# Expert choice: first layer in row tiles of 64, gate in column tiles, batches turned in pairs, weighted experts added on GpSimd

**Trace summary.** One profiled execution on the slowest core, in us unless ns is written; L12 is line 12 of the kernel. 1 busy time (PEld: TensorE's weight loads), 2 busy tenths in 40 slices (PEclk: granted clock), 3 DMA queues, 4 the chain that ended last, 5 costly groups with the idle time before them and its releaser, 6 DMA issues. The chain is left out here.

```text
span 5032.6 us, 586133 instructions
## 1 busy us (share of the span) xinstructions
PE 4736.6 (94%) x271220; PEld 3953.7 (79%) x271220; DVE 1809.5 (36%) x4639; ACT 1948.7 (39%) x7566; POOL 787.1 (16%) x624
## 2 busy tenths in 40 slices
PE   8979998999997999999999999999999997999999
PEld 6766665444444999999999999999999996777777
DVE  5755555888885111111111111111111112455554
ACT  3421111223322444444444444444444443444454
POOL 1113332222221000000000000000000001444444
PEclk9989998999997999999999999999999998999999
DMA  1110000000000000000000000000000000000000
GB/s 41 41 31 1 0 0 10 8 9 9 9 7 19 5 5 5 5 5 5 5 5 5 5 5 5 5 5 5 5 5 5 5 5 24 19 15 18 15 18 11
DMA packets 112170, 50.86 MB, mean 10 GB/s; under 512 B 99901, under 2 KB 100862, under 8 KB 112110
## 3 DMA queue, kind: packets, MB, share of 16 engines
q1 hardware_dynamic: 110222, 48.17, 4.3%
q10 hardware_dynamic: 1888, 1.87, 0.1%
HBM read 30.68 MB, written 19.27 MB: 10 GB/s over the span
## 5 line engine op out<-in xcount | busy, mean ns | idle before, releaser
L1022 PE MATMUL bank<-rn_h,rn_w_hh 128*32 128x8 f32 x200960 | 2408.5, 179 | 85.8 <-ACT rn_h L1147 78.2
L1022 PEld LDWEIGHTS bank<-rn_h,rn_w_hh 128*32 128x32 f32 x200960 | 2130.7, 111 | 120.8 <-ACT rn_h L1147 113.3
L1147 ACT ACTIVATE rn_h<-bank 128x16 f32<-128x16 f32 x6280 | 1151.8, 183 | 1470.8 <-PE bank L1022 1231.5
L1022 PE MATMUL bank<-rn_h,rn_w_up 128*32 128x32 f32 x25120 | 597.9, 201 | 0.0
L1135 DVE COPY rn_late<-rn_h 128x64 f32<-128x64 f32 x784 | 145.4, 185 | 1094.8 <-ACT rn_h L1147 1094.8
L1118 DVE TENSOR_TENSOR rn_fc<-bank,rn_fc_bias 64x64 f32<-64x64 f32 x393 | 85.1, 216 | 1206.6 <-PE bank L1050 1206.6
L1244 PEld LDWEIGHTS bank<-ep_m_w,ep_m_hT 128*112 128x112 f32 x3584 | 383.8, 179 | 75.7 <-issue 66.8
L1022 PEld LDWEIGHTS bank<-rn_h,rn_w_up 128*32 128x32 f32 x25120 | 434.2, 110 | 4.2
L783 PE MATMUL bank<-ec_w_down,ec_hT 128*112 128x512 f32 x896 | 405.1, 600 | 29.2 <-DVE ec_weighted L904 29.2
L164 POOL MEMSET n_minus_half<- 112x8 f32 x4 | 0.4, 104 | 2674.3 <-POOLq L946 2631.4
L1295 ACT ACTIVATE ep_m_hT<-bank,ep_m_b 128x448 f32<-128x448 f32 x448 | 280.7, 633 | 287.1 <-PE bank L1236 265.2
(11 more groups left out here) (186 smaller groups left out, 4693.2 us busy)
## 6 DMA issues: line engine op xcount, KB each, us to landing
rn_rnn_x<-normed_turned SPq DMA_DIRECT2D x787, 8.0 KB, 1.9
wa_x<-in_x SPq DMA_DIRECT2D x28, 448.0 KB, 4.5
normed_turned<-ec_xT_rnn SPq DMA_DIRECT2D x28, 224.0 KB, 2.7
rnn_out<-rn_fc SPq DMA_DIRECT2D x392, 16.0 KB
ep_rnn<-rnn_out SPq DMA_DIRECT2D x28, 224.0 KB, 2.7
out<-ep_result SPq DMA_DIRECT2D x28, 224.0 KB, 2.3
ec_w_down<-in_ffn_w_down SPq DMA_DIRECT2D x1, 512.0 KB, 3.9
rn_w_hh<-in_rnn_w_hh SPq DMA_DIRECT2D x2, 256.0 KB, 2.9
```

The costliest lines, as they stand in the source:

```text
L1022: return pe.matmul(dst.rearrange("p t b -> p (t b)"), weights, moving, start=start, stop=False, skip_group_check=True, tile_position=(0, Q ...
L1147: act.activation(h[layer][:, :, s % STEP_LOOP], sums[layer][s // GROUP % 2][:, :, s % GROUP], ACT.Tanh)\
```

**Starting point.**

| what | value |
|---|---|
| median time of 3 runs | 5032.09 us (5030.96 to 5034.8) |
| time of the profiled execution | 5034.42 us |
| its span in the profile | 5032.6 us |
| TensorE busy | 4736.6 us (94% of the span) |
| VectorE busy | 1809.5 us (36%) |
| ScalarE busy | 1948.7 us (39%) |
| GpSimd busy | 787.1 us (16%) |
| expert products (L783), first to last start | 851.5 to 1582.7 us |
| recurrence, first to last product with its input (L1022) | 1610.3 to 4220.0 us |

**Reference program.**

```python
# first layer's expert block: x is (8 * 3136, 64)
H = gelu(xf @ W1 + b1)                       # 64 -> 256
probs = softmax(H @ Wg + bg)                 # 256 -> 8 experts
assign = argmax(probs)
for e in range(8):
    y = H @ Wd[e] + bd[e]                    # 256 -> 64
    out = out + where(assign == e, probs[:, e] * y, 0.0)
h = h + out
# second layer: two stacked tanh recurrences over the 3136 tokens, on layernorm(h)
p = x @ W_ih.T + b_ih + b_hh
for t in range(3136): s = tanh(p[t] + s @ W_hh.T)
h = h + (s2 @ fc_w.T + fc_b)
# then a block of 8 experts of which each token takes two
```

**Modification.** In expert choice the first layer's weights lose their zero rows: the two halves of a tile's rows are used as two row tiles of 64, one for even batches and one for odd ones. The gate's product uses 8 columns in place of 64, and its 112 tokens fall into two column tiles (64 and 48). The output for the recurrence is turned in pairs of batches (four turns in place of eight), so it is stored with 128 partitions, the recurrence loads each group of steps with two transfers in place of one, and reads it with a strided pattern; the last stage adds the recurrence's output in that order of batches. VectorE only multiplies by the gates; GpSimd adds the experts of two batches at a time as a tree (512, 256 and 128 columns). The parts of the pipeline are cut smaller and interleaved, and the choice runs one step earlier.

```diff
-        w1 = [sb(f"w1_{which}", [PW, HID]) for which in ("even", "odd")]
+        w1 = sb("w1", [PW, HID])
         b1 = sb("b1", [128, KH])
-        w_gate = sb("w_gate", [128, KH, B * EXPERTS])
+        w_gate = sb("w_gate", [128, KH, EXPERTS])
...
-        weighted = [sb(f"weighted{p}", [TB, EXPERTS, C]) for p in range(2)]
-        chosen = sb("chosen", [TB, BC])
-        xT_rnn = [sb(f"xT_rnn{p}", [C, TB, B]) for p in range(2)]
+        weighted = [sb(f"weighted{p}", [TB, 2, EXPERTS, C]) for p in range(2)]
+        four, two = sb("four", [TB, 2, 4, C]), sb("two", [TB, 2, 2, C])
+        chosen = [sb(f"chosen{p}", [TB, BC]) for p in range(2)]
+        xT_rnn = [sb(f"xT_rnn{p}", [PW, TB, PAIRS]) for p in range(2)]
+        HALVES = ((0, C), (C, TB))
...
             def store(i, par):
-                sp.wait_ge(rnn_copied, i * 2 + 2)
-                sp.dma_start(block_cols(xt, i, TB * B), xT_rnn[par][:].rearrange("c t b -> c (t b)"))\
+                sp.wait_ge(rnn_copied, i + 1)
+                sp.dma_start(block_cols(xt, i, HALF_TOK), xT_rnn[par][:].rearrange("c t b -> c (t b)"))\
                   .then_inc(stored[par], 16)
...
-            def hid(i, par):
-                if is_first(i):
-                    pe.wait_ge(loaded, 8 * 16)
+            def hid(i, par, m):
+                if is_first(i) and m == 0:
+                    pe.wait_ge(loaded, 7 * 16)
                 pe.wait_ge(turned_copied, i + 1)
-                for n in range(2 * KH):
-                    m, side = n // 2, n % 2
-                    wait_count(pe, h_ready, i, 2 * KH, n - 1)
-                    pe.matmul(p_h[n % 2][:, 0:HALF_TOK], w1[side][:, m * 128:(m + 1) * 128], xT[par][:],
-                              start=True, stop=True).then_inc(h_mm, 1)
+                wait_count(pe, h_ready, i, 2 * KH, 2 * m)
+                pe.sem_inc(begun, 1)
+                for side in range(2):
+                    rows = slice(side * C, side * C + C)
+                    mm = pe.matmul(p_h[side][:, 0:HALF_TOK], w1[rows, m * 128:(m + 1) * 128], xT[par][rows],
+                                   start=True, stop=True, tile_position=(side * C, 0))
+                mm.then_inc(h_mm, 1)
...
-            def experts(i, par):
-                for b in range(B):
-                    if b == B // 2:
-                        turn_gates(i, par)
+            def experts(i, par, first, last):
+                for b in range(first, last):
                     wait_count(pe, weighted_ready, i, B, b - 1)
                     for m in range(KH):
                         mm = pe.matmul(p_e[b % 2][0:TB, :], tokens_of(par, m, b), w_down[:, m],
                                        start=(m == 0), stop=(m == KH - 1))
                     mm.then_inc(expert_mm, 1)
+
+            def bias(i, par):
...
+                wait_former(pe, gates_copied, i, ago=1)
                 for b in range(B):
                     for m in range(KH):
-                        mm = pe.matmul(p_gate[0:TB, b * EXPERTS:(b + B) * EXPERTS], tokens_of(par, m, b),
-                                       w_gate[:, m], start=(m == 0), stop=(m == KH - 1))
+                        for lo, hi in HALVES:
+                            mm = pe.matmul(p_gate[lo:hi, b * EXPERTS:(b + 1) * EXPERTS],
+                                           tokens_of(par, m, b)[:, lo:hi], w_gate[:, m], start=(m == 0),
+                                           stop=(m == KH - 1), skip_group_check=True, tile_position=(0, lo))
                 mm.then_inc(gate_mm, 1)
 
-            def turn_rnn(i, par, half):
+            def turn_rnn(i, par):
 
                 pe.wait_ge(norm_rnn.xn_ready, i + 1)
-                wait_count(pe, rnn_copied, i, 2, half)
-                for b in range(B // 2):
-                    at = (half * B // 2 + b) * C
-                    mm = pe.matmul(p_rnn[0:C, b * TB:(b + 1) * TB], norm_rnn.xn[:, par, at:at + C], ident[0:TB, 0:TB],
-                                   start=True, stop=True)
-                mm.then_inc(rnn_turned, 1)
-
-            pipeline(pe, [(1, hid), (2, experts), (3, lambda i, par: turn_rnn(i, par, 0)), (1, gate), (0, turn),
-                          (3, lambda i, par: turn_rnn(i, par, 1))], NBLK)
+                wait_former(pe, rnn_copied, i, ago=1)
+                for p in range(PAIRS):
+                    tr = pe.transpose(p_rnn[:, p * TB:(p + 1) * TB], norm_rnn.xn[:, par, p * PW:(p + 1) * PW],
+                                      ident[0:TB, 0:TB])
+                tr.then_inc(rnn_turned, 1)
+
+            hid_part = lambda m: lambda i, par: hid(i, par, m)
+            some = lambda first, last: lambda i, par: experts(i, par, first, last)
+            pipeline(pe, [(1, hid_part(0)), (2, some(0, 2)), (1, hid_part(1)), (2, some(2, 4)), (2, turn_gates),
+                          (1, gate), (2, some(4, 6)), (3, turn_rnn), (2, some(6, B)), (2, bias), (0, turn)], NBLK)
...
-            def copy_rnn(i, par, half):
-                act.wait_ge(rnn_turned, i * 2 + (half + 1))
-                if half == 0:
-                    wait_count(act, stored[par], i, 8, -8 * par)
-                b0 = half * B // 2
-                act.activation(xT_rnn[par][:, :, b0:b0 + B // 2].rearrange("c t b -> c b t"),
-                               p_rnn[0:C, 0:HALF_TOK].rearrange("c (b t) -> c b t", b=B // 2), ACT.Copy)\
+            def copy_rnn(i, par):
+                act.wait_ge(rnn_turned, i + 1)
+                wait_count(act, stored[par], i, 8, -8 * par)
+                act.activation(xT_rnn[par][:].rearrange("c t b -> c b t"),
+                               p_rnn[:, 0:HALF_TOK].rearrange("c (b t) -> c b t", b=PAIRS), ACT.Copy)\
                    .then_inc(rnn_copied, 1)
 
-            pipeline(act, [(1, gelu), (2, exp), (2, copy_gates), (3, lambda i, par: copy_rnn(i, par, 0)),
-                           (0, copy_turned), (3, lambda i, par: copy_rnn(i, par, 1))], NBLK)
+            pipeline(act, [(1, gelu), (2, copy_gates), (1, exp), (3, copy_rnn), (0, copy_turned)], NBLK)
...
-            def weigh(i, par):
-                def sum_experts(b):
-                    dve.wait_ge(weighted_ready, i * B + (b + 1))
-                    dve.tensor_reduce(chosen[:, b * C:(b + 1) * C], weighted[b % 2][:].rearrange("p e c -> p c e"),
-                                      X, ALU.add).then_inc(chosen_ready, 1)
-
-                wait_former(dve, added, i, 2, ago=1)
-                for b in range(B):
+            def weigh(i, par, first, last):
+                for b in range(first, last):
                     dve.wait_ge(expert_mm, i * B + (b + 1))
-                    wait_count(dve, chosen_ready, i, B, b - 1)
-                    dve.tensor_tensor(weighted[b % 2][:], p_e[b % 2][0:TB, :].rearrange("p (e c) -> p e c", e=EXPERTS),
+                    wait_count(dve, folded, i, 12, b // 2 * 3 - 5)
+                    dve.tensor_tensor(weighted[b // 2 % 2][:, b % 2],
+                                      p_e[b % 2][0:TB, :].rearrange("p (e c) -> p e c", e=EXPERTS),
                                       gates[par][:, b * EXPERTS:(b + 1) * EXPERTS].unsqueeze(2)
                                       .broadcast_to([TB, EXPERTS, C]), ALU.mult).then_inc(weighted_ready, 1)
-                    if b:
-                        sum_experts(b - 1)
-                sum_experts(B - 1)
-
-            def add(i, par):
+
+            def add_bias(i, par):
                 h = block_cols(hidden, i)
                 dve.wait_ge(bias_mm, i + 1)
                 dve.tensor_tensor(h, h, p_bias[0:TB, :], ALU.add).then_inc(added, 1)
-                dve.wait_ge(chosen_ready, i * B + B)
+
+            def add_chosen(i, par):
+                h = block_cols(hidden, i)
+                dve.wait_ge(folded, i * 12 + 12)
                 dve.wait_ge(added, i * 2 + 1)
-                dve.tensor_tensor(h, h, chosen[:], ALU.add).then_inc(added, 1)
+                dve.tensor_tensor(h, h, chosen[par][:], ALU.add).then_inc(added, 1)
...
+            weigh_some = lambda first, last: lambda i, par: weigh(i, par, first, last)
+            pipeline(dve, [(3, add_chosen), (3, settle), (3, norm_rnn.bind_centre(dve)), (2, weigh_some(0, 1)),
+                           (0, norm.bind_centre(dve)), (2, weigh_some(1, 2)), (3, norm_rnn.bind_sum(dve)),
+                           (2, weigh_some(2, 3)), (0, norm.bind_sum(dve)), (2, weigh_some(3, 4)), (1, choose),
+                           (2, weigh_some(4, 6)), (1, make_gates), (2, weigh_some(6, B)), (2, add_bias)], NBLK)
 
         @block.gpsimd
         def _(pool):
             norm.gpsimd_setup(pool)
             norm_rnn.gpsimd_setup(pool)
-            pipeline(pool, [(3, norm_rnn.bind_square(pool)), (0, norm.bind_square(pool)),
-                            (3, norm_rnn.bind_scale(pool, rnn_turned, 2)), (0, norm.bind_scale(pool, turned))], NBLK)
+
+            def fold(i, par, p):
+
+                pool.wait_ge(weighted_ready, i * B + (2 * p + 2))
```

(71 more changed lines are left out.)

**Outcome.** Run time went up by 0.72%.

The changed kernel takes 5067.57 us (median of 4 runs, 5065.47 to 5074.81), the kernel before 5032.37 us in the runs beside it. The ratio is 1.0072 (95% interval 1.0055 to 1.0089): 0.7% slower, where a gain of 1.6% was forecast. The profiled execution's span is 5073.0 us, before 5032.6 us.

What follows compares the result with a forecast made beforehand. GpSimd's loop in expert choice, about 23 us a block, was to be the limit, just above TensorE. From 26.0 to 23.1 us over 28 blocks saves 81 us, less some drain: 4950 us, range 4908 to 4992.

Steps and rivals of the forecast that it cites:

- expert choice would fall from 26.0 to 23.1 us a block: Expert choice, per block: 2.9 us saved, times 28 blocks 81 us, less a few us of longer drain.
- the gate: Expert choice on TensorE: 3.4 us a block, estimated at 2 with short loads and 8 columns.
- both sides of the first layer: Expert choice on TensorE: two sides side by side save about 3 us a block, including the wait for the Gelu.
- the turns: Expert choice on TensorE: turns for the recurrence fall from 2.0 to 0.6 us a block.
- the expert products were to stay at 14 us a block: Expert choice on TensorE: the expert products keep their 14 us a block.
- The savings that the forecast names for TensorE: Gate, first layer, turns and the 1.0 us weighting wait; said to leave 20 to 21 us a block, nearer 22 with handovers.
- GpSimd's adds: Expert choice on GpSimd: three adds come to 2.3 us a pair of batches, 9.2 us a block.
- VectorE's centring: At each step's start GpSimd waits some 4 us more while VectorE adds the result, centres and weighs.
- its loop: GpSimd's loop in expert choice: about 23 us a block, becoming the limit just above TensorE.
- some 2 us of handovers: Expert choice on GpSimd: handovers bring its block to about 19 us, before the 4 us wait for VectorE.
- the two loads of the recurrence have steps of slack and should cost nothing: Recurrence: loading each group by two transfers was claimed to add no time.
- The rival named: Recurrence: strided input slows input products (261.6 us) 1.6 times, adding 157 us, kernel about 5110 us; chance of slower 0.05.

**Why the prediction was wrong.**

**The stage that was changed: right in kind, under-sized.** The forecast was that expert choice would fall from 26.0 to 23.1 us a block and save 81 us in all; it fell from 26.1 to 22.5 us, the expert products take 629.0 us in all in place of 731.2, and the recurrence starts 111 us earlier. The estimates for TensorE were close: the gate 2.0 us a block in the trace (2 forecast), both sides of the first layer 2.05 us plus 0.9 us of waiting for the copy before them (5.2 us before with the wait, so 2.2 us saved where 3 were forecast), the turns 0.55 us (0.6 forecast). One term did not hold: the expert products were to stay at 14 us a block and are busy 15.6. The savings that the forecast names for TensorE, 1.4, 3, 1.4 and 1.0 us, would leave 19.2 us of 26.0, not the 20 to 21 it states. GpSimd's adds cost 2.45 us a pair (2.3 forecast), and it waits 3.8 us a block for VectorE's centring (65.3 us in 17 blocks; 4 forecast).

**GpSimd was not the limit.** The forecast let its loop end last at 23 us, with some 2 us of handovers between its instructions. Those handovers are nearly nothing: over 67 pairs of batches the second add waits 5.3 us in all and the third 6.7 us. In a steady stretch of 130 us (1130 to 1260 us) GpSimd is busy 97.14 us and TensorE 121.80, whose expert products wait only 1.0 us for weighted results in 380 us. TensorE stays the busiest engine. It also runs at a lower mean clock: the granted clock of the stretch is 0.96 (before 1.00), that is, mostly at 2.4 GHz with short falls to 1.2 GHz, and the expert products are busy 15.6 us a block in place of 14.4. Between 860 and 1431 us the trace has fifteen such falls of 3.4 us; the kernel before has none between 851 and 1571 us. Each of the fifteen begins at the end of the gate's 64 instructions of 8 columns or at most three expert instructions behind them, though not every block has one. One of them: first a window that holds it (us, busy us and instructions of TensorE, its weight loads, VectorE, ScalarE and GpSimd, then the granted clock, 0.50), then TensorE's instructions at its start (start us, us, what ran and how often):

```profile
1242.90:1246.30 3.40, 3.40 (x5) 1.23 (x6) 2.91 (x6) 0.26 (x1) 3.24 (x5) 0.50 0.00 0
1240.87 2.00 PE L802 MATMUL bank<-ec_w_gate,ec_hT 128*64 128x8 f32 x64 [0.44 <-ACT ec_gatesT L846]
1242.80 5.38 PE L785 MATMUL bank<-ec_w_down,ec_hT 128*112 128x512 f32 x8
```

Eight expert instructions in a row take 3.69 us at the full clock and 5.38 us here, 1.69 us more. Fifteen falls at that price are 25 us, an estimate from this one fall. No run changed the gate alone, so it is not shown that its short products bring the falls.

**The step that failed: "the two loads of the recurrence have steps of slack and should cost nothing".** They have the slack: TensorE waits 0.4 us in 2762 us for loads to land. The recurrence takes 153 us more all the same, 2762.5 in place of 2609.7, and this is the main cause of the measured outcome. Every load of 64 rows is followed, some 300 ns after its issue ends, by a pause of about 130 to 155 ns in TensorE's stream of products (at one place of the loop 101 to 116 ns), whether or not its data is waited for. The change doubles those loads from two to four in eight steps. With the two loads of a group merged into one transfer and all else as in the changed kernel, the kernel took 4923.58 us, and the recurrence fell from 2762.5 to 2608.8 us. With each load of the kernel before issued a second time into a tile that nobody reads, its recurrence rose from 2609.7 to 2748.6 us. Without the 153 us the changed kernel would stand at about 4915 us, inside the forecast range of 4908 to 4992: the stage's own gain, 30 us larger than forecast, was not what put the forecast out.

**Why so small a pause counts.** The two layers of the recurrence take turns: 32 products of one run while ScalarE makes the tanh of the other. A product group that ends late makes its tanh late and the next group with it. On average over the rounds, the time between two tanh at the place of the second load goes from 427 to 617 ns, 190 ns for a pause of 154. The two pauses more in each round add 390 ns to 6615 ns; 392 rounds make 152 us, the 153 measured.

**The rival named was not it.** The way to a slower kernel was given as a strided reading that slows the input products, at about 5110 us. Those products are busy 261.9 us against 261.6 before, and the merged transfer keeps the strided reading at full speed. The kernel did become slower, by 0.7% to 5067.57 us, through the recurrence as feared, but by another mechanism; a chance of 0.05 was too small for a path that had not been looked into.

**It is not the number of transfers, nor their pieces.** With each load of the kernel before cut into two of 32 rows, five transfers in a round in place of three, the kernel took 4936.6 us, 1.9% less than before, and eight steps 6.38 us in place of 6.62. In the changed kernel, loads of 32 rows and 64 bytes, nine transfers in a round, gave 4846.61 us, 3.8% under the kernel before (5038.28 us beside it): the gain of the stage and the pauses of the old loads on top. Each load of the kernel before cut by steps into two of 64 rows and 64 bytes, read contiguously, gave 5174.15 us. The rows of a transfer decide, of the sizes tried: 64 rows pause TensorE with pieces of 64 and of 128 bytes, 32 rows don't with either; 128 pieces in one transfer bring pauses of about the size of one of 64.

The Trainium skill's page "SBUF — State Buffer", in "Who interferes with whom", says of the access of engines to SBUF, the memory that their tiles lie in, that "DMA never contends with a compute engine". No run here shows which part of the core the pause comes from. What they do show is that issuing a transfer can hold up a compute engine that needs none of its data: 153 us here for two loads more in each round. Where that sentence is read as "a transfer off the path is free", the measurement decides against it.

What stays open is the mechanism. The pause comes some 300 ns after the end of the issue and before the load's first packets, which in the kernel before move 0.77 us after the issue has ended, so it is not their traffic. Nor is it a matter of the wait for them. The traces record no packet of the queues that carry instructions between 2000 and 4000 us, in any of the eight kernels, so no recorded fetch of instructions over those queues stands behind it; whether the pause lies elsewhere in how instructions reach TensorE was not tried. In these loads the issue grows with the rows (316 ns for 32, 473 ns for 64), so the runs do not tell a cause in the rows from one in the length of the issue. The store of 64 rows in each round is followed by a slower stretch as well, 108 to 137 ns in all eight kernels, and no run tried it with fewer rows.

**What to carry to other kernels.**

A transfer that is off the path with microseconds of slack is not free where an engine runs a tight chain of short instructions: count the transfers in the loop and their rows, and compare the same stretch of that engine's instructions with and without one. In such a loop, fewer transfers of 64 rows or several of 32 can be worth more than the stage that was being tuned; here cutting each load into two of 32 rows was worth 1.9% by itself. When a layout is changed to spare work in one stage, look at how often the stage that reads it runs.

**What the runs showed of the hardware that was not expected.**

- In the loop of the recurrence an issue on SyncE's queue takes 316 ns for a load of 32 rows, 473 ns for one of 64 and 610 ns for one of 128 pieces, and only those of 64 and more are followed by the pause in TensorE's stream. Rows alone do not set the time of an issue: the second load of 64 rows into the spare tile took 548 ns, and the store of expert choice took 474 ns with 64 rows of 3584 bytes (before) and 332 ns with 128 rows of 1792 bytes (changed).
- GpSimd's adds hold up small instructions of VectorE. The subtraction of the maximum (L884, 112x64) took 1260 ns on average beside the tree, where it took 225 ns before. The Trainium skill's page "SBUF — State Buffer", in "Who interferes with whom", says that a VectorE instruction with two inputs in SBUF contends with a GpSimd instruction that reads SBUF; this case's trace agrees, since the subtraction started at 1199.46 us while the first add (1199.34 us, 1.26 us long) ran, and ended 0.08 us after it:

```profile
1199.34 1.26 POOL L942 TENSOR_TENSOR ec_four<-ec_weighted 112x512 f32<-112x512 f32 x1
1199.46 1.22 DVE L884 TENSOR_TENSOR ec_shifted<-ec_logits,ec_top 112x64 f32<-112x64 f32 x1
```

- Row tiles of 64 and column tiles of 64 and 48 rows do run side by side with float32: four instructions of 448 columns, two for each side, take 1.02 us as a group, where two for one side alone took 1.02 us before; the gate's two column tiles, busy 33.1 and 31.0 us in the 380 us, cover 33.1 us together.
